# Attention scores by row groups of 32, two pairs of heads at a time, and a narrower spread of the queries

## The edit

The queries are spread into two copies only, one for the even and one for the odd head of every pair (2 x 128 = 256 columns); the rows of other pairs stay in. The scores of a pair contract over the pair's 32 rows alone. The scores of two pairs are issued together at every second step, alternating between the two, and wait until both masks of the pairs before are done; VectorE masks both pairs one after the other.

```diff
-        qz = sb("qz", [P, DC, 2, HPC, UQ])
+        qz = sb("qz", [P, DC, 2, 2, UQ])
...
+            after(nc.gpsimd.tensor_tensor(own_head[:, 0:4], own_head[:, 0:4], own_head[:, 4:8], ALU.add))
+            after(nc.gpsimd.tensor_tensor(own_half[:], own_head[:, 0:2], own_head[:, 2:4], ALU.add))
...
                 if p >= 2 or nth:
-                    pe.wait_ge(masked, 2 * (n - 1))
-                heads = slice(p % PPC * 2, p % PPC * 2 + 2)
+                    pe.wait_ge(masked, 2 * n)
                 for u in range(2):
-                    last = mm(psS[:, p % 2, u * WIN:(u + 1) * WIN], qz[:, c, u, heads, :].rearrange("p h t -> p (h t)"),
-                              kT[:, c, u * UQ:u * UQ + WIN], start=True, stop=True)
-                last.then_inc(s_ready, 1)
+                    for m in (p, p + 1):
+                        r = slice(m % PPC * 2 * HD, (m % PPC + 1) * 2 * HD)
+                        last = mm(psS[:, m % 2, u * WIN:(u + 1) * WIN], qz[r, c, u, :, :].rearrange("p h t -> p (h t)"),
+                                  kT[r, c, u * UQ:u * UQ + WIN], start=True, stop=True)
+                        if u == 1:
+                            last.then_inc(s_ready, 1)
...
-                    if live:
+                    if live and s % 2 == 0:
                         scores(i, s, nth)
...
-                v.tensor_tensor(qz[:, c, :, :, :], bcast(qT[:, c, :].rearrange("p (u t) -> p u t", u=2), HPC, 2),
-                                bcast(bcast(own_head[:], UQ, 2), 2, 1), ALU.mult).then_inc(q_kept, 1)
+                v.tensor_tensor(qz[:, c, :, :, :], bcast(qT[:, c, :].rearrange("p (u t) -> p u t", u=2), 2, 2),
+                                bcast(bcast(own_half[:], UQ, 2), 2, 1), ALU.mult).then_inc(q_kept, 1)
...
-                    if live:
+                    if live and s % 2 == 0:
                         mask_pair(i, s, nth)
+                        mask_pair(i, s + 1, nth)
```

More of the change, by code:

```diff
@@ L98, in build @@
         own_head = sb("own_head", [P, HPC])
+        own_half = sb("own_half", [P, 2])
         rk_head = sb("rk_head", [P, LH])
```

## What the kernel has to compute

```python
qb = q.reshape(B, H, nb, bs, hd)
scores = jnp.einsum('bhnqd,bhnkd->bhnqk', qb, kb) * scale
scores = jnp.where(allowed, scores, NEG)
attn = jax.nn.softmax(scores, axis=-1)
out = jnp.einsum('bhnqk,bhnkd->bhnqd', attn, vb)
```

## The kernel as it stood

| | us |
|---|---|
| median of 3 runs (1355.46 to 1358.93) | 1357.52 |
| profiled execution, and its span | 1354.16, 1352.6 |
| first scatter starts, last scatter starts to land | 123.30, 460.38 |
| TensorE starts on the first expert rows | 465.53 |
| first gather starts, last gather starts to land | 993.57, 1340.86 |
| a block of the second half (one spread at 1209.55, the next block's at 1231.29) | 21.74 |
| busy in 1100 to 1330 (230 us): TensorE, VectorE, ScalarE, GpSimd | 222.73, 205.62, 171.14, 181.41 |
| granted TensorE clock there, as a share of full speed | 1.00 |

### Profiler output for the unedited kernel

One profiled execution on the slowest core, in us unless ns is written; L12 is line 12 of the kernel. 1 busy time (PEld: TensorE's weight loads), 2 busy tenths in 40 slices (PEclk: granted clock), 3 DMA queues, 4 the chain that ended last, 5 costly groups with the idle time before them and its releaser, 6 DMA issues.

```text
span 1352.6 us, 38389 instructions
## 1 busy us (share of the span) xinstructions
PE 1254.3 (93%) x9266; PEld 1162.8 (86%) x9267; DVE 846.5 (63%) x3412; ACT 901.3 (67%) x2383; POOL 709.9 (52%) x868
## 2 busy tenths in 40 slices
PE   3958999999999399999999999999999999999996
PEld 3937999999999398889889888988989899998985
DVE  6976666666666144444444444443358898989897
ACT  2416777777778266666666666666667777777774
POOL 6814777777777412223222222200057777777775
PEclk9978999999999699999999999999999999999998
DMA  8106555453333356777766767665523333333332
GB/s 251 64 33 256 180 179 198 155 190 116 112 110 108 113 184 210 219 217 219 224 208 218 211 214 223 206 187 162 164 89 107 108 110 105 109 107 113 108 109 86
DMA packets 151277, 212.47 MB, mean 157 GB/s; under 512 B 20930, under 2 KB 126147, under 8 KB 150211
## 3 DMA queue, kind: packets, MB, share of 16 engines
q1 hardware_dynamic: 117442, 114.41, 27.1%
q0 software_dynamic: 33792, 97.56, 22.7%
HBM read 111.24 MB, written 100.66 MB: 157 GB/s over the span
## 4 chain that ended last, share of the span: by engine, by line
PE 76%; DVE 12%; issue 6%; POOL 2%; DMA 1%; DVEq 1%; ACT 1%; SPq 0%; POOLq 0%; ACTq 0%
PE psS L960 22%; PE psS L833 9%; PE psT L944 5%; PE psO L969 5%; PE psM L969 5%; PE psT L847 4%; DVE x_all L1588 3%; PE psQ L780 2%; PE psV L791 2%; PE psQ L801 2%; PE psV L820 2%; PE psT L861 2%; PE psT L860 2%; POOL slot_rows L599 1%; PE psT L859 1%
## 5 line engine op out<-in xcount | busy, mean ns | idle before, releaser
L960 PEld LDWEIGHTS psS<-sm,wt 128*128 128x128 f32 x2560 | 299.4, 192 | 40.8 <-ACT sm L1220 37.4
L960 PE MATMUL psS<-sm,wt 128*128 128x128 f32 x2560 | 325.5, 281 | 3.6 <-ACT sm L1220 1.3
L658 POOL DMA_INDIRECT shared_mem<-slot_outs,idx_st x256 | 267.1, 1043 | 74.3 <-issue 67.6
L599 POOL DMA_INDIRECT slot_rows<-x_out_st,idx_st x256 | 252.2, 985 | 76.9 <-issue 65.0
L1235 ACT COPY wt<-shared_mem 128x512 f32 x320 | 197.9, 618 | 102.4 <-issue 98.3
L1126 ACT ACTIVATE pr<-sm,nmax 128x192 f32<-128x192 f32 x512 | 205.2, 449 | 55.7 <-DVE nmax L1537 54.1
L833 PE MATMUL psS<-kT,qz 128*128 128x192 f32 x1024 | 225.2, 343 | 10.6 <-DVE qz L1480 8.3
L1614 DVE TENSOR_TENSOR prT<-psS,prT 128x256 f32<-128x256 f32 x160 | 68.0, 425 | 218.0 <-ACT prT L1226 218.0
L567 POOL DMA_DIRECT2D shared_mem<-in_L_ffn_We_gate x56 | 39.4, 704 | 312.6 <-PE psM L969 159.8
L833 PEld LDWEIGHTS psS<-kT,qz 128*128 128x128 f32 x1024 | 164.4, 192 | 18.1 <-issue 10.6
L1537 DVE CUSTOM_DVE_ANT_0 sm<-psS,pr 128x192 f32<-128x192 f32 x512 | 162.0, 354 | 22.1 <-issue 18.3
(11 more groups left out here) (266 smaller groups left out, 2365.5 us busy)
## 6 DMA issues: line engine op xcount, KB each, us to landing
pr<-slot_rows SPq DMA_DIRECT2D x160, 256.0 KB, 3.1
slot_outs<-sm SPq DMA_DIRECT2D x160, 256.0 KB, 2.4
slot_rows<-wt SPq DMA_DIRECT2D x16, 512.0 KB
shared_mem<-in_L_ffn_We_gate POOLq DMA_DIRECT2D x56, 128.0 KB, 3.6
shared_mem<-in_L_ffn_We_up POOLq DMA_DIRECT2D x56, 128.0 KB, 3.8
shared_mem<-in_L_ffn_We_down POOLq DMA_DIRECT2D x56, 128.0 KB, 3.8
x_all<-in_L_attn_x SPq DMA_DIRECT2D x4, 1024.0 KB, 10.3
xn_tiles<-sm SPq DMA_DIRECT2D x32, 128.0 KB, 1.7
```

Source lines behind the costliest of these rows:

```text
L599: pool.indirect_dma_start(slot_rows, bass.IndirectOffsetOnAxis(ap=idx_st[:, j, k:k + 1], axis=0), x_out_st[:, j % 2, :], None).then_inc(sc ...
L658: pool.indirect_dma_start(rows_in[:, j, k, :], None, slot_outs, bass.IndirectOffsetOnAxis(ap=idx_st[:, j, k:k + 1], axis=0)).then_inc(rows ...
L960: last = mm(psS[:, j % 2, (2 * a + n) * P:(2 * a + n + 1) * P], wt[j % 2][:, a, c, n * F:(n + 1) * F], xsT[:, j % 2, a, c, :], start=(c == ...
```

## Timing with the edit

Run time went up by 1.0%.

Median 1370.01 us against 1356.65 us in ten runs each: ratio 1.0102, 95% interval 1.0082 to 1.0121. The change makes the kernel 13 us slower. The profiled execution took 1368.37 us, its span is 1366.4 us.

The account below looks back on a forecast made before the run. The prediction took GpSimd's scatters and gathers to bound both attention halves. Gains of 15 us in the second half and 5 in the first gave 1357.5 - 20 = 1337.5; it predicted 1337 us, 8 in 10 between 1328 and 1352.

Parts of the forecast that it names:

- The limit: Both attention stages: GpSimd bounds them, its 256 scatters and 256 gathers issued with only its own 0.30 us between them.
- The narrower spread gives GpSimd back 15 us of stretched gathers and 5 us of scatters: Query spread of 256 columns taking about 0.42 us: 15 us back in the second half, 5 in the first.
- The scores fall by 2.9 us a block: Scores on TensorE, 5.8 us of a 21.75 us block: 2.9 us less if row groups overlap fully, otherwise nothing.
- The first half gains 5 us: First attention half: 5 us back from less stretched scatters; faster scores there only lengthen the wait for scatters.
- The step that failed: Second half: VectorE loses 1.6 us a block and TensorE some, needed to follow GpSimd down to about 20.8 us.
- The term put at nothing: the clock: TensorE's granted clock: the prediction has no term for it and does not mention it.
- The counter-case, 1365 us: Both halves: no overlap, 192 ns weight load exposed at eight shape changes a block, 1365 us; slower given 0.08.

## Review

### Why the prediction was wrong

Main cause: VectorE now does the masks of two pairs one after the other, the work behind them, which TensorE needs, comes late, and TensorE's clock falls to half far more often. With nothing but the masks put back at their own steps the kernel takes 1339.25 us against 1354.04 us before: faster by 1.2%, where the change as it stands is slower by 1.0%. In the second half, where VectorE also adds the gathered rows, the masks side by side take 1.3 us a block (21.6 us at full clock, against 20.3 with the masks at their own steps); in the first half blocks take 20.3 us either way. That uses up what the change had won: before, a block of the second half took 21.74 us. The loss itself is the clock's: from 1131 us on it falls to half (1.2 GHz) once a block, for 6.8 us, which takes another 2.3 us (23.9 against 21.6). Nine blocks at 2.3 us are 21 of the 22.8 us that the second half lost. With the masks at their own steps the clock falls 4 times there instead of 12.

- The limit: GpSimd sets the end of both attention halves. Right for the kernel before, whose gathers stood 0.30 us apart and waited 5.5 us in all for TensorE. It ceased to hold in the second half after: GpSimd waits 30 us there for TensorE. With the masks apart it waits 12 us.
- The narrower spread gives GpSimd back 15 us of stretched gathers and 5 us of scatters. Right for the gathers: 267.1 to 253.1 us, and 253.2 with the masks apart. The scatters fell from 252.2 to 247.7 us, but with the same spread and the masks apart they take 252.6, so that part of the agreement is not shown to be the spread's: none lasts longer than 1.22 us there (1.89 before), but more of them are stretched a little (33 over 1 us against 29). The spread takes 0.42 us, as VectorE's other product of 256 columns had shown.
- The scores fall by 2.9 us a block if two row groups overlap fully. They do overlap, and eight pairs fell from 8 x 0.73 to 4 x 0.85 us, by 2.4.
- The first half gains 5 us: the last scatter starts 8.7 us earlier, of which 1.5 is an earlier first scatter (121.8 against 123.3 us). With the masks apart, only 1.9 us are gained between the first and the last scatter.
- The step that failed: "VectorE also loses 1.6 us a block, and TensorE some, which the second half needs to follow GpSimd down to about 20.8 us a block". Less busy time was taken for a shorter block, and the block takes 21.6 us at full clock, 23.9 with the fall. VectorE's busy time did drop (18.1 us in a block against 19.4), but its order was changed: two masks stand ahead of the residual sum and of the copy of the values, and in a block at full clock TensorE waits 0.59 and 0.28 us for them. The chain of the kernel before ran through VectorE in this half (the sum of the gathered rows alone is 14.7% of it between 1180 and 1250 us); a sum of busy times could not show what a new order on that engine does. With the masks apart the block takes 20.3 us: the step held for all of the change but this.
- The term put at nothing: the clock. The kernel before holds 2.4 GHz throughout the second half, and the prediction took that for given; the falls cost some 21 us. Neither TensorE's waits nor the 32-row matmuls explain them alone. Against the waits: with the same order over 128 rows (1380.03 us) TensorE idles 1.4 us a block and the clock stays full in the second half; with 32 rows issued one pair at a time (1459.53 us) it falls for 10.2 us in every two blocks while TensorE hardly waits; and with 1.7 us more matmuls a block to fill the waits (1366.4 us) it falls 3 times instead of 12 in the second half, but 4 times instead of once in the first, where TensorE then does not wait at all. Against the rows alone: with 32 rows in pairs and the masks apart it falls 4 times in the second half, with them side by side 12 times.
- The counter-case, 1365 us, came near the measured 1370 by luck. It had row groups that do not overlap, with an exposed weight load of 192 ns (the mean of the scores' weight loads in the page before) at each of eight changes of form a block. The pairs do overlap (0.85 us for two, 0.84 for one). A cost of that size shows only when pairs are issued singly: passing into 32 rows and out takes about 0.1 + 0.1 us each time, 1.7 us a block.

What stays open: by what way the placing of the masks makes the clock fall more often, and whether the 32-row matmuls lower it through the smaller part of the array that they use or through the changes of form. No run changed the rows without the form.

### What to carry to other kernels

When a change packs two units of work together on one engine, look at what stood between them on the other engines: the second unit now delays it, and where that engine is nearly full the loss can exceed the gain. Put back only the side that need not be paired: TensorE needs two pairs at once to overlap its row groups, VectorE's masks do not. And do not take the granted clock of the kernel before for the kernel after, when matmuls use fewer rows: read it from the clock column by stretch, also where TensorE does not wait.

### What the runs showed of the hardware

- Two interleaved 32-row matmul sequences in different row groups (f32, 192 columns) run in the time of one: eight records 0.85 us, four 0.84 us. One alone took 0.84 us, where it took 0.73 over 128 rows, and started 0.1 us later after the matmul ahead of it. The Trainium skill (TensorEngine Tiling (Array Packing), Key Properties) says that tiles work in parallel and that a change of tiling mode drains TensorE. The trace agrees with the first; the 0.1 us that it costs to pass into 32 rows, and again out, fit a drain, but no row shows one as such.
- TensorE's clock fell to 1.2 GHz for 10.2 us with TensorE idle only 0.43 of the 40.9 us ahead of it, in the kernel with one 32-row pair at each step. The Trainium skill (TensorE: Matmul & The Clock Gate, Why this matters for your kernels) ties drops in the middle of a kernel to idle gaps between matmuls; here the measurement differs, since there was no such gap, and a kernel with more idle time over 128 rows (1.4 us in each block of 22.8) kept 2.4 GHz in its second half.
- GpSimd's scatters and gathers are stretched by VectorE's 1024-column product of two SBUF tensors: a gather took 1.81 us when it began inside one and 0.95 when it met nothing. The longest of 256 gathers was 1.82 and 1.96 us in the two kernels with 1024 columns, and 1.20 to 1.23 us in the four with 256; the mean 1043 and 1068 ns against 971 to 990. In the change itself that took 14 us off the 256 gathers.
